# Two-layer graph kernel: layer-2 masks built by bitwise AND and XOR on bytes, and the maxima between the layers taken through TensorE

**Profiler page.** The page is one execution under the profiler, slowest core; times in us unless marked ns, Lnnn a source line. Parts: engine busy times, 40 slices in busy tenths (PEclk is TensorE's granted clock), DMA queues, the critical chain, the costliest instruction groups (busy, mean ns, idle before and its releaser), DMA issues.

```text
span 730.2 us, 17238 instructions
## 1 busy us (share of the span) xinstructions
PE 651.9 (89%) x6527; PEld 571.4 (78%) x6527; DVE 602.8 (83%) x1312; ACT 573.4 (79%) x789; POOL 133.9 (18%) x194
## 2 busy tenths in 40 slices
PE   0689999999999999934779999999999999999994
PEld 0479999999988899923557888888888888888883
DVE  6767676677586676775999999999999999999993
ACT  3797877877877777735887988888888888989793
POOL 3916015344453432002210000000000000000000
PEclk9999999999999999965999999999999999999998
DMA  8999999999999999210004040303060000000000
GB/s 188 109 108 143 194 125 182 162 144 181 169 142 156 168 109 98 41 57 15 1 0 156 1 155 11 143 9 146 7 205 14 0 14 0 14 0 14 0 14 15
DMA packets 36811, 62.28 MB, mean 85 GB/s; under 512 B 9919, under 2 KB 30321, under 8 KB 35476
## 3 DMA queue, kind: packets, MB, share of 16 engines
q0 software_dynamic: 12800, 25.01, 34.2%
q1 hardware_dynamic: 22918, 36.00, 14.4%
q10 hardware_dynamic: 1038, 0.56, 0.3%
HBM read 121.15 MB, written 15.40 MB: 187 GB/s over the span
## 4 chain that ended last, share of the span: by engine, by line
PE 71%; DMA 11%; DVE 8%; issue 5%; ACT 4%; POOL 1%; ACTq 0%; DVEq 0%
PE ps L576 43%; PE ps L514 17%; PE ps L498 9%; DMA arena<-in_adj_dram 8%; DVE arena L1081 4%; ACT mask L692 1%; DMA arena<-class_code 1%; PE ps L530 1%; ACT arena L770 1%; ACT arena L644 1%; DMA class_code<-mask 1%; PE ps L523 1%; DVE arena L1094 1%; POOL arena L412 1%; DMA mask<-in_L_gnn_y_dram 1%
## 5 line engine op out<-in xcount | busy, mean ns | idle before, releaser
L576 PE MATMUL ps<-arena 128*128 128x258 f16 x3200 | 363.1, 274 | 26.2 <-DVE arena L1094 10.1
L576 PEld LDWEIGHTS ps<-arena 128*128 128x128 bf16 x3200 | 311.5, 98 | 77.8 <-issue 13.4
L1081 DVE SCALAR_TENSOR_TENSOR arena<-arena,mask 128x500 bf16<-128x500 f32 x400 | 282.3, 747 | 0.0
L692 ACT ACTIVATE mask<-ps 128x1000 fp8e5<-128x1000 f32 x200 | 199.0, 1008 | 46.3 <-PE ps L498 44.6
L760 ACT ACTIVATE arena<-arena 128x1000 bf16<-128x1000 bf16 x200 | 198.6, 1037 | 35.2 <-PE ps L576 18.2
L514 PE MATMUL ps<-arena 128*128 128x257 f16 x1600 | 209.7, 273 | 0.8 <-DVE arena L1032 0.4
L1032 DVE TENSOR_SCALAR arena<-mask 128x1000 fp8e5<-128x1000 uint8 x200 | 138.9, 695 | 79.4 <-ACT mask L692 76.4
L514 PEld LDWEIGHTS ps<-arena 128*128 128x128 fp8e5 x1600 | 147.5, 97 | 19.4 <-DVE arena L1032 1.5
L498 PE MATMUL ps<-arena 128*128 128x125 fp8e5 x1400 | 107.3, 220 | 12.9 <-DMA arena<-class_code 6.5
L412 POOL DMA_DIRECT2D arena<-in_adj_dram x140 | 95.3, 688 | 114.6 <-PE ps L498 104.3
L498 PEld LDWEIGHTS ps<-arena 128*128 128x128 fp8e5 x1400 | 91.9, 99 | 20.7 <-DMA arena<-in_adj_dram 7.4
(11 more groups left out here) (132 smaller groups left out, 309.8 us busy)
## 6 DMA issues: line engine op xcount, KB each, us to landing
mask_spill<-mask SPq DMA_DIRECT2D x20, 625.0 KB, 10.6
mask<-mask_spill SPq DMA_DIRECT2D x5, 2500.0 KB, 9.4
arena<-in_adj_dram POOLq DMA_DIRECT2D x35, 327.7 KB, 25.0
arena<-in_adj_dram POOLq DMA_DIRECT2D x35, 219.2 KB, 22.4
arena<-f_row SPq DMA_DIRECT2D x10, 250.0 KB, 6.4
xs<-in_x_dram SPq DMA_DIRECT2D x9, 256.0 KB, 5.9
arena<-in_L_gnn_h_dram SPq DMA_DIRECT2D x9, 256.0 KB
out_dram<-xs SPq DMA_DIRECT2D x10, 224.0 KB
```

Of the source, the lines that this page charges most:

```text
L576: last = nc.tensor.matmul(acc_b[:, t, m, :], src[:, p % 4, j * GW + t * RB:j * GW + t * RB + P], xm[:, k, m].rearrange("p h c -> p (h c)") ...
L692: nc.scalar.activation(mask[:, g % HALF, o * KS:(o + 1) * KS, t * RB:(t + 1) * RB].rearrange("p (b k) c -> p b k c", b=2), banks_of(("octe ...
L1081: last = nc.vector.scalar_tensor_tensor(vbuf[:, p % 4, j * GW:(j + 1) * GW], f1b[:, dsn(q % HALF * GW, GW)], nf2[:, k:k + 1], m, ALU.is_gt ...
```

**Old kernel.**

| | value |
|---|---|
| median of three runs | 732.36 us |
| lowest to highest | 731.63 to 733.43 us |
| the profiled execution's own time | 732.02 us |
| its span in the profile | 730.2 us |
| TensorE busy (matmuls) | 651.9 us, 89% |
| VectorE busy | 602.8 us, 83% |
| ScalarE busy | 573.4 us, 79% |
| GpSimd busy | 133.9 us, 18% |

**Computes.**

```python
# N = 5000 nodes, F = 128 features, adj: 5000 x 5000 zeros and ones
h = relu(layernorm(x))
a = adj * (y @ y.T)                                  # layer 1: edges between nodes of one class
x = x + 0.9 * (a / max(sum|a|, 1e-12)) @ h + 0.1 * h0
h = relu(layernorm(x))
Wh = h @ W;  f1 = Wh @ a1;  f2 = Wh @ a2             # layer 2: attention over adj
e = leaky_relu(f1 + f2.T, 0.2)
att = softmax(where(adj > 0, e, -9e15), axis=-1)
x = x + relu(att @ Wh)
```

**Change tried.** Layer 1's byte is now stored as a scaled value without offset, so that an edge has bit 0x40 set, and an edge within one class is 0x44. In layer 2 a relu with a scale of 2^40 (ScalarE, three of four source tiles) or a comparison times 2 (VectorE, the fourth) writes a byte `above`. VectorE then works on 2000 bytes at a time, as 500 words of 32 bits: the positive mask is edge bit AND `above`, the negative one is the edge bit XOR the positive mask. Both are fp8 tiles, in five slots of four source tiles; pairs become quads. The two GpSimd reductions become a transpose, a maximum, a diagonal and a matmul with ones; GpSimd's scaling of features moves to VectorE and the feature scaling gets two buffers. TensorE's and ScalarE's loops over the turns are written out. `sf2` is f2 times 2^40, `edge_bits` four bytes 0x40.

Blocks of removed lines that stand whole in the kernel above are left out.

```diff
 YB = N // RB
 EDGE = 32768.0
 SAME = 9.0
-UNIT = 2.0 / EDGE
+CODE_SCALE = 3.75 / (EDGE + SAME - 0.5)
+SAME_CODE = 0x44
+EDGE_BIT = 0x40
...
 BATCH = (0, 3 * T, 6 * T, NT)
 ACT_ROWS = (1, 2, 3, 5, 6, 7, 9)
 Z_SLOTS = 3
 EARLY = NT - T
-EARLY_PAIRS = 2
-SLOT_W = 2 * GW + 4
+ACT_SCALES = (4,)
+QUADS = GROUPS
+QUAD_W = T * GW
+C_SLOTS, M_SLOTS = 2, 5
+SLOT_W = QUAD_W + 4
+EARLY_QUADS = 3
+ACT_K = T - 1
 TAIL = (range(0, T - 1), range(T - 1, T))
-NEG_ACT = (5,9,13)
...
-        vbuf = at(12920, 2 * SLOT_W, BF16).rearrange("p (s c) -> p s c", s=4)
-        mpos = at(14928, 2 * SLOT_W, BF16).rearrange("p (s c) -> p s c", s=4)
-        mneg = at(16936, 2 * SLOT_W, BF16).rearrange("p (s c) -> p s c", s=4)
+        mpos = at(12920, M_SLOTS * SLOT_W // 4, F8).rearrange("p (s c) -> p s c", s=M_SLOTS)
+        mneg = at(15425, M_SLOTS * SLOT_W // 4, F8).rearrange("p (s c) -> p s c", s=M_SLOTS)
+        above = at(17930, C_SLOTS * QUAD_W // 4, F8).rearrange("p (s k c) -> p s k c", s=C_SLOTS, k=T)
...
+        hsb = at(36 * TW, P)
         f1t = [at(12408 + P * i, P) for i in range(2)]
         bcol, dcol, bwc, dwc, sc, ac, cc = (at(20096 + NT * i, NT) for i in range(7))
         mw = at(20416, P)
...
-        zs = stage[:, :].rearrange("p (t m c) -> p t m c", t=T, m=2)
+        zs = [v.rearrange("p (t m c) -> p t m c", t=T, m=2)
+              for v in (stage[:, :], at(19064, T * 2 * F1))]
...
             add_parts(GROUPS - 2)
             add_parts(GROUPS - 1)
...
             pe.wait_ge(f12_set, 2)
-            nc.tensor.transpose(ps[0:NT - EARLY, 0, 0:P], f1c[:, EARLY:NT], ident[:]).then_inc(f1t_raw, 1)
-            pe.wait_ge(f1t_set, 2)
+            nc.tensor.transpose(ps[0:NT - EARLY, 6, 0:P], f1c[:, EARLY:NT], ident[:]).then_inc(f1t_raw, 1)
             pe.wait_ge(staged, UNITS)
+            pe.wait_ge(pm_set, 1)
+            nc.tensor.transpose(ps[0:2, 4, 0:P], pm, ident[:]).then_inc(pm_raw, 1)
+            pe.wait_ge(ones2_set, 1)
+            pe.wait_ge(dg_set, 1)
+            nc.tensor.matmul(ps[:, 5, 0:2], ones2, dg, start=True, stop=True).then_inc(gm_raw, 1)
             def mean_wh():
                 pe.wait_ge(hsb_set, 1)
                 nc.tensor.matmul(ps[:, 2, 0:F], hsb, wx[:, 0:F], start=True, stop=True).then_inc(mean_raw, 1)
-                pe.wait_ge(mw_set, 1)
             mean_wh()
...
             def turn(q, first=False):
-                for p in range(PAIRS):
-                    if first and p % 2 == 0:
-                        pe.wait_ge(xm_set, p // 2 + 1)
...
-                    pe.wait_ge(mn_set, q * PAIRS + (p + 1))
+                for c in range(QUADS):
+                    if first:
+                        pe.wait_ge(xm_set, c + 1)
+                    pe.wait_ge(mp_set, q * QUADS + (c + 1))
+                    pe.wait_ge(mn_set, q * QUADS + (c + 1))
                     for t in range(T):
-                        if p == 0 and not first:
+                        if first and c == 0 and t == 1:
+                            pe.wait_ge(mw_set, 1)
+                        if first and c == 0 and t == T - 1:
+                            pe.wait_ge(f1t_set, 2)
+                        if c == 0 and not first:
                             pe.wait_ge(evac, q * T + (t + 1 - T))
-                        for j in range(2):
-                            k = 2 * p + j
+                        for j in range(T):
+                            k = T * c + j
                             for m, src in enumerate((mpos, mneg)):
                                 last = nc.tensor.matmul(
-                                    acc_b[:, t, m, :], src[:, p % 4, j * GW + t * RB:j * GW + t * RB + P],
+                                    acc_b[:, t, m, :], src[:, c % M_SLOTS, j * GW + t * RB:j * GW + t * RB + P],
                                     xm[:, k, m].rearrange("p h c -> p (h c)"),
                                     start=(k == 0), stop=(k == NT - 1))
-                        if p == PAIRS - 1:
+                        if c == QUADS - 1:
                             last.then_inc(tile_done, 1)
-                    if p < PAIRS - 1:
...
                         pe.wait_ge(tile_done, q * T + T)
                         pe.sem_inc(m_used, 1)
             pe.wait_ge(none_left, 2)
-            turn(0, first=True)
-            with pe.Fori(1, GROUPS) as q:
-                turn(q)
+            for q in range(GROUPS):
+                turn(q, first=q == 0)
...
                          ].rearrange("p (b k) c -> p b k c", b=2),
-                    banks_of(("octet", s))[:, :, 0:GR].rearrange("p b (k c) -> p b k c", k=4), ACT.Copy, scale=UNIT,
-                    bias=-(EDGE + SAME) * UNIT, saturate=False).then_inc(mask_set, 1)
+                    banks_of(("octet", s))[:, :, 0:GR].rearrange("p b (k c) -> p b k c", k=4), ACT.Copy,
+                    scale=CODE_SCALE, saturate=False).then_inc(mask_set, 1)
...
             act.wait_ge(f1t_raw, 1)
             nc.scalar.copy(f1t[0][0:EARLY, :], ps[0:EARLY, 2, 0:P]).then_inc(f1t_set, 1)
+            def compare(q, c, ks):
+                n = q * QUADS + c
+                if n >= C_SLOTS:
+                    act.wait_ge(mp_set, n - C_SLOTS + 1)
+                for j in ks:
+                    k = c * T + j
+                    last = nc.scalar.activation(above[:, c % C_SLOTS, j, :],
+                                                f1b[:, q % HALF * GW:(q % HALF + 1) * GW], ACT.Relu,
+                                                bias=sf2[:, k:k + 1], scale=SIGN_SCALE, saturate=False)
+                last.then_inc(above_act, 1)
             deviation(GROUPS - 1)
...
+            act.wait_ge(x1_set, GROUPS * T)
+            compare(0, 0, range(T))
             relu_h(GROUPS - 1, ps[:, 0:2, :])
+            compare(0, 1, range(T))
             collect(GROUPS - 1, ps[:, 2:4, :])
             def hi_features(c):
...
+                if c in ACT_SCALES:
+                    if c >= 2:
+                        act.wait_ge(xm_set, c - 1)
+                    for m, factor in enumerate((bwc, dwc)):
+                        for t in range(T):
+                            k = c * T + t
+                            last = nc.scalar.activation(zs[c % 2][:, t, m, :], wh[:, k, 0:F1], ACT.Copy,
+                                                        scale=factor[:, k:k + 1])
+                    last.then_inc(zx_act, 1)
+                    act.wait_ge(zx_act, ACT_SCALES.index(c) + 1)
+                else:
+                    act.wait_ge(zx_dve, c + 1 - sum(a < c for a in ACT_SCALES))
+                if c == GROUPS - 1:
+                    act.wait_ge(mean_raw, 1)
+                nc.scalar.copy(xm[:, c * T:(c + 1) * T, :, 0, :], zs[c % 2]).then_inc(zx_hi, 1)
             def evacuate(q):
...
+            def turn(q):
+                act.wait_ge(f1_in, q * 16 + 16)
+                for c in range(QUADS):
+                    compare(q, c, range(ACT_K))
+                    if c == 2:
+                        act.wait_ge(ac_set, 2)
+                        evacuate(q - 1)
+                    if c == 6:
+                        act.wait_ge(mw_set, 1)
+                        edgeless(q - 1)
+                    if c == 8:
+                        divide(q - 1)
             act.wait_ge(sm_set, 2)
             nc.scalar.activation(bcol, f2c, ACT.Exp, bias=sm[:, 0:1]).then_inc(bd_set, 1)
             nc.scalar.activation(dcol, f2c, ACT.Exp, bias=sm[:, 1:2], scale=SLOPE).then_inc(bd_set, 1)
             act.wait_ge(f1t_raw, 2)
...
+            nc.scalar.copy(f1t[1][0:NT - EARLY, :], ps[0:NT - EARLY, 6, 0:P]).then_inc(f1t_set, 1)
+            compare(0, 2, range(T))
+            act.wait_ge(f12_set, 2)
+            for c in range(GROUPS):
+                hi_features(c)
+                if c == 0:
+                    act.wait_ge(row_set, 2)
+                    nc.scalar.activation(ac, ac, ACT.Exp).then_inc(ac_set, 1)
+                    nc.scalar.activation(cc, cc, ACT.Exp).then_inc(ac_set, 1)
+                elif c + 2 < QUADS:
+                    compare(0, c + 2, range(T))
+            for q in range(1, GROUPS):
                 turn(q)
             evacuate(GROUPS - 1)
             for i, tiles in enumerate(TAIL):
...
-                    0.0, None, ALU.is_equal, saturate=False).then_inc(g_set, 1)
+                    float(SAME_CODE), None, ALU.is_equal, saturate=False).then_inc(g_set, 1)
             class_codes()
...
+            def compare(q, c, ks):
+                n = q * QUADS + c
+                if n >= C_SLOTS:
+                    dve.wait_ge(mp_set, n - C_SLOTS + 1)
+                for j in ks:
+                    k = c * T + j
+                    last = nc.vector.tensor_scalar(above[:, c % C_SLOTS, j, :],
+                                                   f1b[:, q % HALF * GW:(q % HALF + 1) * GW],
+                                                   nf2[:, k:k + 1], 2.0, ALU.is_gt, ALU.mult, saturate=False)
+                chain(last)
```

(135 more changed lines are left out.)

32 lines of the change are left out of this document (10 added, 22 removed).

**Predicted.** It took TensorE to bound the nine steady turns and the helpers the first. From 732.4 us it subtracted 6.5 (steady turns) and 14 (first turn) and added 0.5 (between the layers): 712 us, range 704 to 720.

**After the run.** The edit saved 2.3% of the run time.

The kernel after takes 715.93 us (median of four runs, 715.65 to 716.06) against 732.78 us for the kernel before, run beside it. The ratio is 0.9771, with a 95% interval of 0.9754 to 0.9788: 16.8 us, 2.3%, faster. The profiled execution took 715.84 us, its span is 713.9 us.

A forecast was written before the change was run, and what follows sets the result against it.

The forecast's parts named there:

- the first turn: Layer 2's first turn: VectorE needs 4.1 us per quad, so it lasts 39 to 40 us instead of 54, 14 saved.
- The term of the steady turns: Nine later turns of layer 2: quads give evacuation 2.7 us of lead, closing the 0.75 us edge gap, 6.5 us saved.
- the term between the layers: Before layer 2's first matmul: 5.9 us idle goes, comparisons, TensorE steps and scaling replace it; first matmul 0.5 us later.
- the prediction's own three pieces: VectorE's work per quad in the first turn: low part 1.22 us, scaling 1.3 us, and a further 1.5 us.
- The way to the other side: Layer 2's bitwise passes on one-byte tiles run at half rate: VectorE 39 us a turn, about 740 us; slower 0.05.

**Why the prediction was right, and where its terms were off.**

The forecast was faster, 712 us with a range of 704 to 720; the kernel took 715.93 us. Its largest term, the first turn, is the main cause, with 11.2 of 16.8 us; the prediction named what bounded this turn before the change, but not what bounds it after. The term of the steady turns had a wrong mechanism, the term between the layers came out within 0.1 us when counted from the end of layer 1, and the end of the kernel was not in the sum.

**The first turn, main cause of the gain.** The prediction said that helpers bound the first turn, that VectorE bounds it still after the change with 4.1 us per quad (four source tiles), and that the turn falls from 54 to 39 or 40 us. The first half holds: before, VectorE was busy 41.0 of 41.0 us in that turn and a quad took 5.2 us. It was not waiting for ScalarE's copy, as the prediction had it, since it had no idle time. The second half does not: VectorE's quad takes 3.8 us after the change (the prediction's own three pieces add up to 4.0, not 4.1), VectorE has 3.6 us to spare in 26, and TensorE, busy 25.7 of 26.0 us, bounds the turn. The turn takes 40.5 us because its matmuls take 39.3, some of them at 1.2 GHz, and the next turn then starts 1.2 us after them, 0.1 us after ScalarE has evacuated its first tile. That this lies close to 39 or 40 is luck. What VectorE's load costs was tested: with the bitwise passes of that turn done twice a quad took 5.3 us and the turn 48.3. With only the scaling put back on ScalarE and GpSimd it took 45.05 us, with ScalarE at 25.5 of 27 us. So of 11.2 us gained, 4.5 come with the new place of the scaling and 6.7 with the rest.

The prediction gave VectorE's comparisons, its low halves and a wait as the reasons of the long turn before. Of the 5.2 us per quad, 0.79 us was none of these. Nine comparisons of that turn ran beside a product of GpSimd and took 1.52 us each instead of 0.73, 7.1 us in all; GpSimd has no product there after the change. The 6.7 us therefore come from lighter passes, from masks made further ahead, and from the end of this slowing, and how much each gives is not shown. What moving GpSimd's product alone would have given was not tried.

The term's size is off too: the prediction took 54.0 us for the turn from a stretch that ended at 392.4, 2.2 us after turn 1 had begun. The turn was 51.8 us, and the gain 11.2 us instead of 14. The gap ahead of 390.23 in TensorE's timeline marks the boundary.

**The steady turns: wrong mechanism, smaller gain.** The prediction laid the gap at each turn's edge, which it put at 0.75 us, to evacuation that came too late, and let the change close it for 6.5 us (nine times 0.75 is 6.75). The measured gap was 0.86 us, and it was not the evacuation: the tile needed next had been evacuated by 463.21, 0.3 us before the turn's last matmul ended, and TensorE started at 464.36, 0.87 us after that matmul. With TensorE's loop alone written out the gap fell to 0.30 us, which is the wait for the turn's own last matmul and is still there after the change. The other 0.57 us were the loop's way back. The Trainium skill, page Runtime: NRT & Kernel Launch, section Instruction fetch mechanics, says that a taken branch to code outside the instruction window forces a fetch before work can go on. The run agrees that the branch costs time, 0.57 us; that it is a fetch, no run here shows. The profile had named an evacuation as the releaser, though that had ended 1.15 us before. The prediction's reason is true of a smaller part: with the loop alone written out a turn takes 36.39 us, because its matmuls then wait 0.3 us for evacuations. In the kernel after, where TensorE takes four source tiles per step, no such wait is left and the turn takes 36.11; it differs in more than that, so the cause of this part is argued and not tested alone. In sum a turn fell by 0.50 us, from 36.61 (the prediction's 36.36 came from a stretch that began 1.06 us into a turn) to 36.11. Seven turns gave 3.5 us, turn 1, which also lost other waits, 1.4 and the last turn nothing: 4.9 us instead of 6.5. The prediction was right that the helpers stay hidden there: in a later turn of 36.1 us VectorE is busy for 21.7 and ScalarE for 24.1.

**Between the layers.** The prediction let the 5.9 us idle before GpSimd's first product go and put comparisons, four steps through TensorE (2 us) and VectorE's scaling in its place, for a first matmul 0.5 us later. It came 1.2 us later, at 339.64 and not 338.47. From the end of layer 1, which fell 0.6 us later, it is 0.5 us. Two of these pieces were measured alone. With the maxima through TensorE in the kernel before, the idle time was gone, and the kernel took 728.27 us, 4.0 less. With the reductions back in the kernel after, this stretch was 2.1 us shorter, which is the price of the steps through TensorE. So the idle time needs both, the reductions and other work of GpSimd behind them. The Trainium skill, page GPSIMD Engine Reference, section 2.1 Instruction dispatch, gives approximately 6 us for the first call to a freshly loaded kernel, with no visible instruction. The 5.9 us are of that size; that code is loaded in them, no run here shows.

**The tail, not in the sum.** The prediction had nothing for the end. Evacuation of the last turn ended 1.80 us after the last matmul before (721.56 and 719.76), and 0.87 after (705.70 and 704.83), since with four source tiles per step the four tiles are finished 0.9 us apart and no longer 0.45. That is 0.9 us; with 0.5 us in the rest of the end, which was not looked into, it is 1.4 us.

**The way to the other side** that the prediction named, bitwise passes at half the rate, did not come: a pass over 2000 bytes as 500 words of 32 bits takes 739 ns, against 730 ns for the 500-element comparison before it in the later turns (747 over the whole kernel, slowed ones included). The Trainium skill, page VectorE: DVE Perf Modes, section The TRN2 errata, names the same trick for a copy of bf16 data read as INT32: fewer elements for the same bytes. The trace agrees for bytes read as words.

**What to carry to other kernels.**

Where one turn of a loop also prepares the data for the rest, look at it apart: an engine that is hidden in nine turns of ten bounded the tenth, and two thirds of the gain lay there. Where an engine is busy without a gap, compare the duration of one instruction there with the same one elsewhere before its busy time counts as work. A forecast can hit the length of a stretch and miss the engine that bounds it: name the engine, and check that too. Find a turn's boundaries from TensorE's gaps, not from round times, before its length goes into a sum. A gap at a loop's edge has more than one candidate, and the releaser that the profile names is one of them; if the named work had ended well before, ask what the loop itself costs, and expect a removed gap to uncover the next wait.

**What the runs showed of the hardware.**

- The way back of TensorE's loop cost 0.57 us a turn (gap 0.87 us with the loop, 0.30 us written out), of which 0.3 us came back as waits for evacuation.
- A comparison of VectorE with two tensor inputs (500 elements) took 1.52 us instead of 0.73 whenever a GpSimd product of 516 elements ran beside it, nine times in the kernel before and nine times in each of the two kernels made from it; GpSimd's product took 1.16 to 1.48 us there and 1.05 beside an idle VectorE.
- After GpSimd's two reductions, GpSimd stood idle for 5.9 us before its next product with all inputs ready; without the reductions the product started within 0.1 us of its factors. With the reductions, but no product behind them, GpSimd stood 11.3 us at the kernel's start instead, and layer 1 ended 3.6 us later; why is open.
- A VectorE pass with two bitwise operations on 500 words of 32 bits took 739 ns, about as long as one with two f32 operations on 500 elements (730 ns in later turns), so that one pass covers 2000 byte masks instead of 500 elements.
